# A graph attention kernel: gather indices written further ahead, and slot lists made at a lower rate

### What is the reference?

```python
def reference(x, src, dst, qW, kW, vW):            # x: 50000 x 128, 50000 edges
    h = relu(layernorm(x))
    q = (h[src] @ qW).reshape(-1, 4, 32)
    k = (h[dst] @ kW).reshape(-1, 4, 32)
    v = (h[dst] @ vW).reshape(-1, 4, 32)
    e = exp(clip(einsum("ehd,ehd->eh", q, k), -10, 10))
    att = e / (segment_sum(e, src, N)[src] + 1e-8)
    return x + segment_sum((att[:, :, None] * v).reshape(-1, 128), src, N)
```

### What was edited?

Three things are done. ScalarE writes the indices of pair k + 8 at step k, where it was k + 6, and starts its steps two earlier. Eight of the sixteen rounds of field 1 are made on VectorE before its first step of the second stage. In the loops a maximum comes behind pairs 0 and 4 of each eight and a replacement with its copy behind pairs 1 and 5, where they came behind every even and every odd pair; the loops that carry this span 20 rounds of eight pairs instead of 12.

```diff
-    SQUEEZE = (1, 5, 9, 13)
+    EARLY = 8
+    SQUEEZE = (1, 5, 13, 21)
+    AHEAD = 8
...
             def squeeze(m, b, f, m0):
-                if b % 2 == 0:
+                if b % 4 == 0:
                     dve.max(t_top[:], t_row[:, f]).then_inc(st_top, 1)
-                else:
+                elif b % 4 == 1:
                     dve.match_replace(t_row[:, f], t_top[:], t_row[:, f], 0.0).then_inc(st_left, 1)
-                    dve.tensor_copy(t_slots[:, f, bass.ds((m - m0) * (4 * DEEP) + b // 2 * 8, 8)],
+                    done = 0 if f > 1 else 8 * EARLY
+                    dve.tensor_copy(t_slots[:, f, bass.ds((m - m0) * 16 + (done + b // 4 * 8), 8)],
                                     t_top[:]).then_inc(st_slots, 1)
+
+            def squeeze_early():
+                for r in range(EARLY):
+                    dve.max(t_slots[:, 1, 8 * r:8 * r + 8], t_row[:, 1]).then_inc(st_top, 1)
+                    dve.wait_ge(st_top, ROUNDS + r + 1)
+                    dve.match_replace(t_row[:, 1], t_slots[:, 1, 8 * r:8 * r + 8], t_row[:, 1], 0.0).then_inc(st_left, 1)
+                    dve.wait_ge(st_left, ROUNDS + r + 1)
...
             columns(0)
+            squeeze_early()
             for k in range(DEEP):
                 step(0, k)
...
-                mi, bi, ki = later(m, b, 6, DEEP)
+                mi, bi, ki = later(m, b, AHEAD, DEEP)
                 if there(ki, NP):
                     need(act, sa_T, ki - DEEP + 1)
                     act.activation(a_idx[:, bi, :], dst_col[:, bass.ds(2 * ki, 2)], ACT.Copy).then_inc(sa_idx, 1)
...
-            attend(act, step, first=-6, pauses=[(f * LOOPS // FIELDS - 1, filled) for f in range(1, FIELDS)])
+            attend(act, step, first=-AHEAD, pauses=[(f * LOOPS // FIELDS - 1, filled) for f in range(1, FIELDS)])
...
-                pe.wait_ge(*((st_slots, ROUNDS * f) if f else (st_top, ROUNDS)))
+                pe.wait_ge(*((st_slots, ROUNDS * f - EARLY) if f else (st_top, ROUNDS)))
```

More of the change, by code:

```diff
@@ L71, in gnn_kernel @@
     LOOPS = NP // DEEP
-    SQUEEZE = (1, 5, 9, 13)
-    assert all(hi - lo == 2 * ROUNDS // DEEP for lo, hi in zip(SQUEEZE, SQUEEZE[1:]))
+    EARLY = 8
+    SQUEEZE = (1, 5, 13, 21)
+    AHEAD = 8
+    assert all(2 * (hi - lo) == ROUNDS - (0 if n else EARLY) for n, (lo, hi) in enumerate(zip(SQUEEZE, SQUEEZE[1:])))
     NO_NODE = 1 << 20
```

### What does the profiler show before the change?

One profiled execution on the slowest core, in us unless ns is written; L12 is line 12 of the kernel. 1 busy time (PEld: TensorE's weight loads), 2 busy tenths in 40 slices (PEclk: granted clock), 3 DMA queues, 4 the chain that ended last, 5 costly groups with the idle time before them and its releaser, 6 DMA issues.

```text
span 1048.5 us, 26883 instructions
## 1 busy us (share of the span) xinstructions
PE 871.4 (83%) x6056; PEld 736.4 (70%) x6056; DVE 912.5 (87%) x3133; ACT 804.9 (77%) x2447; POOL 687.2 (66%) x967
## 2 busy tenths in 40 slices
PE   3888888788885488889888988999989898899886
PEld 1566666666664377777777777888878787788875
DVE  8898999999997389999999999888878888888887
ACT  2788887888887377877787877888878887788884
POOL 4665666665651476777776776777767777677773
PEclk9999999999998599999999999999999999999999
DMA  3577777777763356666665666666655666566663
GB/s 107 195 260 249 244 251 252 257 264 241 246 252 138 93 154 157 165 161 158 160 162 155 163 162 158 169 163 170 166 149 164 166 164 169 160 165 166 165 170 89
DMA packets 199431, 188.66 MB, mean 180 GB/s; under 512 B 21529, under 2 KB 172433, under 8 KB 199375
## 3 DMA queue, kind: packets, MB, share of 16 engines
q1 hardware_dynamic: 182991, 154.43, 47.6%
q0 software_dynamic: 16384, 33.59, 13.6%
HBM read 111.04 MB, written 76.89 MB: 179 GB/s over the span
## 4 chain that ended last, share of the span: by engine, by line
issue 38%; PE 27%; POOL 18%; DMA 6%; DVE 5%; ACT 5%; POOLq 1%; ACTq 0%; DVEq 0%
POOL a_h L868 18%; PE p_q L749 9%; PE p_rank L705 8%; DMA a_h<-h_rows,a_idx 6%; PE p_hT L737 4%; ACT n_q L659 3%; PE p_tab L726 2%; PE p_tab L1031 1%; ACT a_off L980 1%; DVE t_left L801 1%; DVE t_slots L799 1%; PE p_rank L1040 1%; PE p_q L1013 1%; PE p_tab L1040 1%; PE p_tab L1034 1%
## 5 line engine op out<-in xcount | busy, mean ns | idle before, releaser
L868 POOL DMA_INDIRECT a_h<-h_rows,a_idx x512 | 492.8, 963 | 215.3 <-issue 165.5
L974 ACT ACTIVATE a_T<-p_tab 128x512 f32<-128x512 f32 x256 | 152.6, 596 | 97.8 <-PE p_tab L1034 89.3
L1031 PE MATMUL p_tab<-ident,a_h 128*128 128x128 f32 x512 | 105.9, 289 | 75.3 <-DMA a_h<-h_rows,a_idx 71.3
L1013 PE MATMUL p_q<-a_res,a_hot 128*98 128x132 f32 x1024 | 159.0, 278 | 7.8 <-DVE a_res L935 5.3
L1013 PEld LDWEIGHTS p_q<-a_res,a_hot 128*98 128x98 f32 x1024 | 140.1, 165 | 34.1 <-DVE a_mean L929 9.9
L749 PE MATMUL p_q<-q_w,n_hT 128*128 128x128 f32 (+1 forms) x784 | 110.6, 285 | 63.5 <-ACT n_q L659 57.5
L980 ACT ACTIVATE a_off<-iota_f,place_col 128x98 f32<-128x98 f32 x512 | 161.8, 367 | 0.0
L670 ACT ACTIVATE n_h<-n_x,n_bias,n_rstd 128x128 f32<-128x128 f32 (+1 forms) x392 | 160.4, 485 | 0.3 <-POOL n_bias L572 0.3
L749 PEld LDWEIGHTS p_q<-q_w,n_hT 128*128 128x128 f32 (+1 forms) x784 | 100.0, 193 | 83.1 <-ACT n_q L659 69.2
L1023 PE MATMUL p_hT<-a_q,a_T 98*128 98x128 f32 x1024 | 157.6, 276 | 0.7 <-ACT a_T L974 0.7
L1023 PEld LDWEIGHTS p_hT<-a_q,a_T 98*128 98x128 f32 x1024 | 136.6, 193 | 1.6 <-ACT a_T L974 1.1
(11 more groups left out here) (118 smaller groups left out, 1632.6 us busy)
## 6 DMA issues: line engine op xcount, KB each, us to landing
a_q<-q_rows SPq DMA_DIRECT2D x256, 98.0 KB
a_x<-in_x SPq DMA_DIRECT2D x255, 98.0 KB
out<-a_out SPq DMA_DIRECT2D x255, 98.0 KB
n_x<-in_x SPq DMA_DIRECT2D x48, 512.0 KB, 4.2
h_rows<-n_h SPq DMA_DIRECT2D x48, 512.0 KB, 5.1
q_rows<-n_q SPq DMA_DIRECT2D x48, 512.0 KB, 5.7
a_h<-h_rows,a_idx POOLq DMA_INDIRECT x512
n_x<-in_x SPq DMA_DIRECT2D x1, 424.0 KB
```

The source lines that it names most:

```text
L868: pool.indirect_dma_start(a_h[:, b, j, :], None, h_dram, bass.IndirectOffsetOnAxis(ap=a_idx[:, b, j:j + 1], axis=0)).then_inc(sa_h[b], 16)
L974: act.activation(a_T[:, bh % 2].rearrange("p a b -> p (a b)"), p_aT[bh % 2][:], ACT.Relu).then_inc(sa_Tc, 1)
L1013: last = pe.matmul(p_sum[0:BUCKET, j * W:(j + 1) * W], a_hot[:, bp, j, :], a_res[:, c, j, :], start=True, stop=True)
L1031: pe.transpose(p_aT[bh % 2][:, j * 128:(j + 1) * 128], a_h[:, bh, j, :], ident[:])
```

### How long did it take before?

| what | before |
|---|---|
| time, median of 3 runs | 1043.9 us (1040.98 to 1046.61) |
| the profiled execution's own time | 1050.22 us |
| its span | 1048.5 us |
| PE busy | 871.4 us, 83% |
| DVE (VectorE) busy | 912.5 us, 87% |
| ACT (ScalarE) busy | 804.9 us, 77% |
| POOL (GpSimd) busy | 687.2 us, 66% |
| mean granted clock of TensorE | 0.98 |

### What did the forecast say?

The prediction took GpSimd's gathers to pace the second stage, at 2.56 us a pair plus waits for indices. Of 24.6 us of waits it counted 22 to 25 as gained: 1043.9 - 24 = 1020 us, between 1010 and 1034 us.

### Did it help?

Run time went down by 2.9%.

| what | before | after |
|---|---|---|
| time, median of four runs | 1043.55 us (1040.98 to 1046.61) | 1013.51 us (1012.66 to 1013.9) |
| ratio, with its 95% interval | | 0.971 (0.9683 to 0.9737) |
| the profiled execution's own time | 1050.22 us | 1013.79 us |
| its span | 1048.5 us | 1012.1 us |
| DVE busy | 912.5 us, 87% | 913.0 us, 90% |

The kernel is faster by 30.0 us in the medians. The profiled execution of before was a long one, 6.7 us above its median, so the two spans differ by 36.4 us, and the sizes taken from these two traces can be larger than those of median executions.

A forecast was written before the change was run, and what follows sets the result against it.

The forecast's parts named there:

- GpSimd paces the second stage and waits for indices: Second stage, 256 pairs of buckets: GpSimd's 512 gathers set the pace; it waited 49.8 us for index writes.
- The waits come to 24.6 us, and nearly all go: 1020 us: Index-write waits between second-stage gathers, 24.6 us; 22 to 25 us counted as gained, giving 1020 us.
- Two more pairs give some 5 us in hand: Indices written eight pairs ahead instead of six leave GpSimd two more pairs of gathers, some 5 us of work.
- Where slots are made, VectorE must be relieved for the lead to work: Slot-making stretch: VectorE was slower than 2.56 us a pair; halved rate saves some 0.3 us each, below GpSimd's pace.
- GpSimd's pace is 2.56 us a pair: Gathers between 440 and 600 us: 1.28 us each with the issue, 2.56 us a pair, where a pair took 2.69 us.
- The early rounds cost nothing: Ahead of the second stage's first product: eight early rounds need 10 us and fit in 12.35 us of idle time.
- The way to the other side, short buffers that keep the waits, and a slower pace on 64 more pairs: 1050 us: Second stage: short buffers keep the waits, slot making costs some 0.1 us on 64 more pairs, 1050 us; slower had chance 0.05.

### Why was the prediction right, and where its sizes were off?

The main cause of the gain is the lead of the index writes. Eight pairs ahead with slot making untouched took 1018.4 us beside 1046.6 us for the kernel before on that chip, 28 us less; slot making at half rate with six pairs of lead took 1044.5 us, 2 us less.

**GpSimd paces the second stage and waits for indices.** Right, with a limit: of the 256 pairs before, 131 began within 0.85 us of the end of their index write, so for about half of them the loop back to the index set the pace and not GpSimd's own work. After the change none did. Its gathers and the gaps between them filled 682.9 us before and 647.8 us after, and the span fell by about as much, from 1048.5 to 1012.1 us. In the change as made, the gaps are all at the 0.305 us that they cost with nothing missing, 155.7 us in 511 gaps; before there were 34.4 us more.

**The waits come to 24.6 us, and nearly all go: 1020 us.** The direction and the mechanism were right, the term was mis-sized; the time came out at 1013.5 us, inside the range of 1010 to 1034 us. The profile's label splits a gap by what ended it, not into cost and wait. The 24.6 us put down to index writes lay in 28 gaps, which would have cost 28 x 0.305 = 8.5 us anyway, so 16.1 us of them were waits. The 165.5 us called issue lay in 483 gaps worth 147.3 us, so 18.2 us of waits were hidden there. Together 34.3 us. The prediction allowed for a little more if issue time was a hidden wait, and this was over half of all. And not all of the 34.3 us was the loop that the prediction had in mind: 6.3 us lay in four gaps of 1.71 to 1.95 us, where GpSimd's register and semaphore instructions stopped for 3.4 us; they stopped as long after the change, without a gap. With 34.3 us in place of 24 the prediction's sum would have been 1009.6 us, 3.9 us below what was measured: the waits were read from a long execution (1050.2 us) and taken off a median (1043.9 us). The spans differ by 36.4 us and the medians by 30.0 us only for the same reason; the waits of a median execution of this kernel are not on record.

**Two more pairs give some 5 us in hand.** More than is needed. With seven pairs instead of eight the kernel took 1014.4 us (ratio 0.9685 to before, against 0.971 with eight), at the same 155.7 us of gaps. At six the way from the end of a pair's second gather to the start of a gather on the index that it releases was 5.5 us, and the four gathers in hand lasted 5.3 us; a seventh pair adds 2.5 us, and that sufficed.

**Where slots are made, VectorE must be relieved for the lead to work.** Right for that stretch, but it was a small part. With full slot making 64 pairs took 2.72 us each with six pairs of lead and 2.68 us with eight, and in the latter VectorE was busy 157.4 us of 160, so VectorE did hold them; at half rate with eight it was 2.54 us. Yet the stretch had 96 of the 256 pairs, and with the lead alone the 152 pairs behind it went from 2.65 to 2.49 us, 25 us. The relief is worth 2 us without the lead and 2 to 4 us with it (4 us by 1014.4 against 1018.4 us on one chip, where the first has seven pairs of lead and the second eight with full slot making; 2 us by the ratios to before with eight pairs in both, 0.971 and 0.9729). And with slot making taken out of the loops and six pairs of lead the kernel still took 1039.0 us beside 1041.8 us: relief of VectorE doesn't cure a late index.

**GpSimd's pace is 2.56 us a pair.** Too slow. Two gathers of 0.944 us (the median) with two gaps of 0.305 us are 2.50 us, and over the whole stage after the change a pair took 2.53 us (647.8 us for 256). Most of the difference to 2.56 us is that the stretch read had longer gathers, 966 ns in the mean; the rest is waits hidden in the issue time.

**The early rounds cost nothing.** Right. The idle time ahead of the first product fell from 12.35 to 2.39 us, and the product came 10.9 us behind the first gather, as before.

**The way to the other side, short buffers that keep the waits, and a slower pace on 64 more pairs: 1050 us.** It didn't happen: no gap above 0.32 us is left, and the longer stretch ran at 2.54 us a pair. A small cost of that kind exists, though. Without any slot making in the loops and eight pairs of lead the kernel took 1005.6 us, ratio 0.961, with the gaps the same but the gathers 7.6 us shorter in sum (484.5 us, from 492.1 us).

### What carries over to other kernels?

Where one engine issues transfers from values that another engine writes, compare two times from the trace: the loop from the end of a transfer through its consumer to the next value's use, and the work that the lead leaves in hand. If they are equal the issuing engine loses each disturbance, and one item more of lead, in buffers that exist already, may give all of it back. Take the smallest gap between two issues as the cost and count all above it as waits, whatever the profile calls them. Take the waits from the same execution that they are subtracted from.

### What did the runs show of the hardware?

A gather on GpSimd takes 0.94 us, but some take up to 1.20 us. All of these over 1.03 us but the first gather of the stage start within 0.2 us behind the start of one VectorE addition, that of the outputs. Three such pairs in the kernel after, in the timelines of VectorE and GpSimd:

```profile
380.45 0.41 DVE L924 TENSOR_TENSOR a_out<-a_mean,a_x 98x256 f32<-98x256 f32 x1
380.57 1.11 POOL L870 DMA_INDIRECT a_h<-h_rows,a_idx  x1 [0.30 <-issue]
...
383.20 0.42 DVE L924 TENSOR_TENSOR a_out<-a_mean,a_x 98x256 f32<-98x256 f32 x1
383.24 1.20 POOL L870 DMA_INDIRECT a_h<-h_rows,a_idx  x1 [0.30 <-issue]
...
385.89 0.41 DVE L924 TENSOR_TENSOR a_out<-a_mean,a_x 98x256 f32<-98x256 f32 x1
385.99 1.14 POOL L870 DMA_INDIRECT a_h<-h_rows,a_idx  x1 [0.30 <-issue]
```

In the kernel without slot making, here GpSimd and VectorE each by itself, the addition falls inside the gather and nothing is prolonged:

```profile
499.48 0.94 POOL L870 DMA_INDIRECT a_h<-h_rows,a_idx  x1 [0.30 <-issue]
```

```profile
499.79 0.42 DVE L924 TENSOR_TENSOR a_out<-a_mean,a_x 98x256 f32<-98x256 f32 x1
```

Over the whole trace of the kernel after, the 24 gathers that started 0.05 to 0.15 us behind an addition took 1.134 us in the mean; the 150 or so additions that started 0.05 to 0.65 us behind a gather prolonged none. The later in the addition a gather starts, the less it is prolonged: to 1.146, 1.113, 1.061 and 1.009 us in the mean for starts at 0.05 to 0.10 us and so on to 0.20 to 0.25 us behind it, as if the gather stood until the addition, 0.42 us long, was over. Of 512 gathers 38 took over 1.03 us there, and 6 in the kernel without slot making and with eight pairs of lead, where few gathers start in an addition. That it is phase and not slot making in itself shows in the kernel without slot making and with six pairs of lead: 60 long ones. No run moved the addition alone, so the cause is read from the traces and not from an experiment. The addition has both inputs in SBUF (the core's working memory), which the products of the same step, with one input in PSUM (where TensorE's results lie), have not. The Trainium skill, in SBUF — State Buffer, section Who interferes with whom, says that a VectorE instruction with two SBUF inputs contends with a GpSimd instruction that reads SBUF. The trace agrees, if the gather reads its indices at its beginning, which no run here tried by itself. The same section tells of a probe in which tensor_tensor did not stall a GpSimd DMA; these gathers were prolonged, by about 0.2 us.

GpSimd's register and semaphore instructions between the gathers stop for 3.42 to 3.44 us once in every 100 gathers, four times in the stage, whatever the lead. With six pairs of lead each stop leaves a gap of 1.4 to 1.95 us between two gathers; with eight pairs and slot making at full rate one of four does; in the kernel after, none.
